# One score table for sixteen sequences, FFN rows normalised on ScalarE, and new instruction lists

## Chip, cores and metric

One core of one Trainium2 chip. The metric is the device time of one execution in microseconds (us). TensorE is called PE in the profile, VectorE DVE, ScalarE ACT, GpSimd POOL, SyncE SP.

## The reference, cut to what matters

```python
# x: 16 sequences of 128 tokens; emb: 32 levels x 256; FFN 256 -> 1024 -> 256
levels = scan(lvl = clip(lvl + is_open - is_close, 0, 31))
h = emb[levels] * 0.15
h = h + attention(layernorm(h))          # 16 query heads, 4 key heads, head size 16
Wq1, Wq2 = quantize(W1), quantize(W2)    # clip(round(W / (mean(abs(W)) + eps)), -1, 1)
h = h + relu(layernorm(h) @ Wq1.T + b1) @ Wq2.T + b2
```

A token's row depends only on its level and its sequence, so the kernel computes 32 rows for each of the 16 sequences (512 rows) and spreads them to the 2048 tokens at the end. In the attention each level counts as often as it occurs in the sequence.

## The kernel before

All is in `level_tower`, one hand-written list of instructions per engine, tied by semaphores; the order of each list is the order of the calls at its end. The 512 rows are four groups (NG = 4) of four sequences (BG = 4), 128 rows each.

The front part compares the tokens, scans the levels of all sequences (L561), turns them into a one-hot `oh` (L571) and counts (`cnt`, L573), normalises the 32 table rows (`xn1`, L553), and projects them to keys (L809, L812) and queries (L816, L820). Queries and keys are held as a rounded part and a remainder (`qs`, `khi`, `klo`). Absent levels get a large negative number (`neg`, `cabs`).

For each group, `scores` (L840 to L842) computes queries by keys with absent levels masked, VectorE takes maxima (L623) and splits them (L629, L633), PE transposes them (`max_t`, L850), `scores_t` computes the scores in the other orientation (L856, L857), `less_max` (L864) subtracts the maxima, ScalarE takes exponentials, one instruction per sequence (`exps`, L416), `context` (L872) multiplies with the counted values `voc` (GpSimd, L350), VectorE divides (L638, L643), `context_t` (L878) transposes, `ctx_out` (L425) copies in four pieces, `out_proj` (L887) projects, and `add_table` (L657) adds the residual. Row statistics follow (L661, L665, L669); GpSimd raises the variance to the power -0.5 (`rs2`, L362), and `norm_rows` (L673, VectorE) normalises the rows, which are transposed (`rows_t`, L893) and split (`x_hi` L429, `x_lo` L677).

Beside that the FFN weights become -1, 0 or 1: magnitudes with their sums (L392), signs (L396 on ScalarE for W1, L355 on GpSimd for W2), the threshold and the products (`ternary`, L619, 8 instructions of 512 columns), transposes (`weights_t`, L925) and copies (`weights_out`, L403, L405).

The FFN runs over two halves of 256 rows and eight blocks of hidden units: `ffn1` (L943), `hidden` (L439, L441 on ScalarE), `hidden_lo` (L684, L688 on VectorE), `ffn2` (L958) into two banks, `final` (L693), then `spread` (L977) by the one-hot, copies (`result`, L446, L698) and the output transfers (L325). `warm_up` (L787) runs matmuls on zeros at the start.

## Time and profile before

| | us |
|---|---|
| median of 2 runs (59.21 to 60.05) | 59.63 |
| the profiled execution | 59.16 |
| its span, first to last instruction | 57.4 |

The mean granted TensorE clock over the span is 0.944 of full speed. Times within the trace are counted from the start of the span.

### The profile page before, as it was taken

The numbers are of one execution on the slowest core, as the hardware profiler recorded it, in microseconds if no ns is written. First come the engines' busy times: TensorE is split into PE (matmuls) and PEld (weight loads), VectorE is DVE, ScalarE is ACT, GpSimd is POOL, SyncE is SP. The second block draws the span as 40 slices with busy tenths as digits, with TensorE's granted clock in tenths as the row PEclk, the third lists the DMA queues.
The fourth block names the chain that finished last, engine by engine and source line by source line (L and its number), as shares of the span: only waits on it lengthen the run. The fifth ranks groups of instructions, "written<-read, shape, count | busy, mean of one in ns | idle before, by whom it ended". The sixth has DMA issues, their size and how long they took to land.

```text
span 57.4 us, 1108 instructions
## 1 busy us (share of the span) xinstructions
PE 50.4 (88%) x354; PEld 38.7 (67%) x354; DVE 44.0 (77%) x135; ACT 36.5 (64%) x97; POOL 16.5 (29%) x26
## 2 busy tenths in 40 slices
PE   1999999999999999999679999899999999998100
PEld 0332598656577979687458899699996979974000
DVE  1799797685999995669999999999965989427200
ACT  1826419990288948995999498789954897008000
POOL 5423000199999950000940008700000000000000
PEclk9999999558999999999999999999999999999955
DMA  0369699965200000000000000000000086600793
GB/s 0 84 185 212 154 366 420 380 192 132 91 10 0 6 11 0 6 0 0 0 0 0 0 0 0 11 0 0 0 0 0 0 303 209 211 19 0 248 345 138
DMA packets 4495, 5.36 MB, mean 93 GB/s; under 512 B 985, under 2 KB 3978, under 8 KB 4490
## 3 DMA queue, kind: packets, MB, share of 16 engines
q1 hardware_dynamic: 4458, 5.28, 28.7%
q8 instruction: 3, 0.05, 0.4%
q14 instruction: 2, 0.02, 0.1%
q10 hardware_dynamic: 32, 0.01, 0.1%
HBM read 3.19 MB, written 2.10 MB: 92 GB/s over the span
## 4 chain that ended last, share of the span: by engine, by line
PE 62%; DVE 21%; ACT 6%; issue 4%; DVEq 0%
PE psmisc L958 12%; PE psg L787 9%; PE pswt L943 9%; PE psg L977 5%; DVE tern L619 5%; ACT cT L425 4%; PE psg L872 3%; PE psg L864 3%; DVE xn L673 3%; DVE hl L688 2%; PE psg L887 2%; DVE hq L657 2%; DVE st L661 2%; PE psg L840 2%; PE psg L816 2%
## 5 line engine op out<-in xcount | busy, mean ns | idle before, releaser
L439 ACT ACTIVATE hr<-pswt,b1c 128x256 f32<-128x256 f32 x16 | 7.4, 476 | 2.0 <-PE pswt L943 1.8
L958 PE MATMUL psmisc<-w2T,hh 128*128 128x256 f32 x32 | 8.2, 290 | 0.0
L958 PE MATMUL psmisc<-w2T,hl 128*128 128x256 f32 x32 | 8.0, 282 | 0.0
L688 DVE TENSOR_TENSOR hl<-hr,hh 128x256 fp32r<-128x256 f32 x16 | 7.0, 452 | 1.2 <-ACT hh L441 0.7
L355 POOL TENSOR_SCALAR sg<-w 128x1024 bf16<-128x1024 f32 x2 | 7.2, 3624 | 0.0
L943 PE MATMUL pswt<-xhi,w1T 128*128 128x256 f32 x32 | 6.9, 295 | 0.0
L943 PE MATMUL pswt<-xlo,w1T 128*128 128x256 f32 x32 | 6.4, 280 | 0.0
L958 PEld LDWEIGHTS psmisc<-w2T,hh 128*128 128x128 f32 x32 | 6.0, 188 | 0.3 <-issue 0.3
L787 PE MATMUL psg<-warm 128*128 128x512 bf16 x11 | 5.1, 626 | 1.2 <-DVE tiny L517 1.2
L958 PEld LDWEIGHTS psmisc<-w2T,hl 128*128 128x128 f32 x32 | 6.0, 189 | 0.0
L619 DVE SCALAR_TENSOR_TENSOR tern<-aw,thr,sg 128x512 bf16<-128x512 f32 x8 | 5.6, 738 | 0.0
L392 ACT ACTIVATE aw<-w 128x1024 f32<-128x1024 f32 x4 | 4.2, 1052 | 1.9 <-DMA w<-in_L_ffn_W_dram 1.8
L943 PEld LDWEIGHTS pswt<-xhi,w1T 128*128 128x128 f32 x32 | 5.0, 189 | 0.4 <-ACT hr L439 0.3
L425 ACT ACTIVATE cT<-psg 64x128 f32<-64x128 f32 x16 | 4.3, 269 | 1.1 <-PE psg L878 0.8
L943 PEld LDWEIGHTS pswt<-xlo,w1T 128*128 128x128 f32 x32 | 4.9, 188 | 0.0
L362 POOL TENSOR_TENSOR rs<-ve,mhalf 128x2 f32<-128x2 f32 x2 | 1.6, 780 | 11.5 <-DVE ve L669 11.5
L416 ACT ACTIVATE et<-psg,cabs 128x128 f32<-128x128 f32 x16 | 4.6, 366 | 0.3 <-PE psg L864 0.2
L446 ACT ACTIVATE aw<-psg 128x256 f32<-128x256 f32 x6 | 2.0, 384 | 4.2 <-PE psg L977 4.2
L887 PE MATMUL psg<-wo,cT 128*128 128x256 f32 x16 | 4.3, 392 | 0.2 <-ACT cT L425 0.2
L350 POOL TENSOR_TENSOR voc<-vo,cpos 128x272 f32<-128x272 f32 x4 | 2.5, 660 | 6.5 <-DVE cabs L602 6.5
L872 PEld LDWEIGHTS psg<-voc,et 128*128 128x128 f32 x32 | 3.9, 193 | 0.1
L872 PE MATMUL psg<-voc,et 128*128 128x68 f32 x32 | 3.9, 270 | 0.0
(135 smaller groups left out, 111.7 us busy)
## 6 DMA issues: line engine op xcount, KB each, us to landing
w<-in_L_ffn_W_dram SPq DMA_DIRECT2D x4, 512.0 KB, 6.1
out_dram<-aw SPq DMA_DIRECT2D x8, 256.0 KB, 2.6
wq<-in_L_attn_Wq_dram SPq DMA_DIRECT2D x1, 256.0 KB, 2.8
wo<-in_L_attn_Wo_dram SPq DMA_DIRECT2D x4, 64.0 KB
emb<-in_L_tok_level_emb_dram SPq DMA_DIRECT2D x1, 128.0 KB
bo_bc<-in_L_attn_bo_dram SPq DMA_DIRECT2D x1, 128.0 KB, 7.9
b_bc<-in_L_ffn_b_dram SPq DMA_DIRECT2D x1, 128.0 KB, 6.5
wk<-in_L_attn_Wk_dram SPq DMA_DIRECT2D x1, 64.0 KB, 2.0
```

Of the source, the lines that this page charges most:

```text
L355: nc.gpsimd.tensor_scalar(sg[:, 1, i * 1024:(i + 1) * 1024], halves(1, i), 0.0, 0.5, ALU.is_ge, ALU.subtract).then_inc(g_sgn, 1)
L392: nc.scalar.activation(aw[:, w, i * 1024:(i + 1) * 1024], halves(w, i), ACT.Abs, accum_out=asum[:, 2 * w + i:2 * w + i + 1]).then_inc(a_ab ...
L416: nc.scalar.activation(et[:, g, b, :], psg[g][:, b * P:(b + 1) * P], ACT.Exp, bias=cabs[:, n:n + 1]).then_inc(a_exp, 1)
L425: nc.scalar.activation(dst[:, c], src[:, a], ACT.Copy).then_inc(a_cT, 1)
L439: nc.scalar.activation(hr[:, n % NHR, :], pswt[n % 2][:, 0:RH], ACT.Relu, bias=b1c[:, j:j + 1]).then_inc(a_hr, 1)
L619: V.scalar_tensor_tensor(tern[:, w, c], aw[:, w, c], thr[:, w:w + 1], sg[:, w, c], ALU.is_gt, ALU.mult).then_inc(v_tern, 1)
L688: V.tensor_tensor(hl[:, n, :], hr[:, n % NHR, :], hh[:, n, :].bitcast(F32), ALU.subtract).then_inc(v_hl, 1)
L787: mm(psg[0][:, :], warm[:, 0:P], warm[:], start=True, stop=True)
L872: ins = mm(psg[g][:, b * VW:(b + 1) * VW], et[:, g, b, :], voc[:, g * BG + b, :], start=True, stop=True)
L887: ins = mm(psg[g][:, 0:D], cT[:, g, e].rearrange("p b l -> p (b l)"), wo[:, e, :], start=(e == 0), stop=(e == H2 - 1))
L943: ins = mm(pswt[n % 2][:, 0:RH], w1T[:, j, k, :], part[:, k, HALF * h:HALF * (h + 1), :].rearrange("p g n -> p (g n)"), start=(m == 0 and ...
L958: ins = mm(psmisc[r][:, 0:D], part[:, n, r * P:(r + 1) * P], w2T[:, j, :], start=(j == 0 and m == 0), stop=(j == FC - 1 and m == 1))
```

## The change

- The tokens are read three times (one copy per bracket kind, 48 rows), so that one comparison and one subtraction serve; a matmul (`drops`) adds the three, and the level scan reads its result from PSUM. `wqh` becomes 128 columns wide, so two matmuls per half of the model width serve for the queries. The key bias is added by VectorE, the query bias by one early matmul. ScalarE copies the rounded query parts (`query_hi`).
- One score table of 128 x 128 is computed (`scores`). Two scans along levels give running maxima from above and from below (`prefix_max`), two transposes and two matmuls with one-hots of each sequence's highest and lowest level (`top`, from `ends`) give the maxima of all sequences at once (`maxima`); `max_hi` and `max_parts` split them. `gone` and `seln` mask absent levels inside `scores_t` by a third matmul. `less_max` runs once for all four groups.
- `exps` is one instruction per group, without a bias. `ctx_out` is one instruction; `context_t` writes its pieces in the order of the projection by eight matmuls of 64 rows and columns.
- The signs are taken by GpSimd (first half of W1) and VectorE (the other three). GpSimd also makes `xT4`, `rep` and `sel`.
- `norm_rows` moves to ScalarE, as scale `rs2` and bias `mr2`; GpSimd computes `mr2`, minus the mean times `rs2`.
- `keep_warm` puts matmuls of 256 columns on zeros into PE's list. The lists of PE, VectorE and ScalarE are in a new order. In the FFN part of VectorE's list only `add_table(2)` stands ahead of the first two `hidden_lo`; the statistics of the last two groups follow them. The numbers of FFN instructions stay.

The diff, cut to its core ("..." where lines are left out):

```diff
             sp.dma_start(wq[:], Wq.rearrange("(c p) n -> p c n", p=P)).then_inc(d_wq, 16)
-            sp.dma_start(bk1[:], bk.unsqueeze(0)).then_inc(d_bk, 16)
-            sp.dma_start(brow[:], bq.unsqueeze(0)).then_inc(d_bq, 16)
+            sp.dma_start(bkc[:], bk.unsqueeze(0).unsqueeze(2).to_broadcast([2, KVD, 1])).then_inc(d_bk, 16)
...
-            nc.gpsimd.memset(mxr[:].bitcast(F32), 0.0).then_inc(c_misc, 1)
+            pool.wait_ge(a_xT1, 1)
+            nc.gpsimd.tensor_copy(xT4[:], xT1[:].unsqueeze(2).to_broadcast([P, KC, BG, L])).then_inc(g_xT4, 1)
+            pool.wait_ge(c_pnum, 1)
+            nc.gpsimd.tensor_scalar(rep[:], jlev[:], pnum[:, 0:1], None, ALU.is_equal).then_inc(c_rep, 1)
+            nc.gpsimd.tensor_scalar(sel[:].rearrange("p (n l) -> p n l", l=L), jdx[:].unsqueeze(2).to_broadcast([P, GB, L]),
+                                    pnum[:, 3:4], -1.0, ALU.is_equal, ALU.mult).then_inc(c_sel, 1)
+
+            pool.wait_ge(d_w1[0], 16)
+            nc.gpsimd.tensor_scalar(sg[:, 0, 0:1024], halves(0, 0), 0.0, 0.5, ALU.is_ge, ALU.subtract).then_inc(g_sgn, 1)
 
             pool.wait_ge(v_vo, 2)
-            pool.wait_ge(v_cpos, 2)
+            pool.wait_ge(v_cpos, 1)
             for g in range(NG):
                 bs = slice(g * BG, (g + 1) * BG)
                 nc.gpsimd.tensor_tensor(voc[:, bs, :], vo[:].unsqueeze(1).to_broadcast([P, BG, VW]),
                                         cpos[:, bs].unsqueeze(2).to_broadcast([P, BG, VW]), ALU.mult).then_inc(g_voc, 1)
 
...
+                pool.wait_ge(g_rs2, h + 1)
+                for g in gs:
+                    nc.gpsimd.tensor_scalar(mr2[:, g:g + 1], mv2[:, g, 0:1], rs2[:, g:g + 1], -1.0, ALU.mult, ALU.mult).then_inc(g_mr2, 1)
...
+            def query_hi(i):
+                act.wait_ge(p_q, 1)
+                c = slice(64 * i, 64 * i + 64)
+                nc.scalar.activation(qs[c, :].rearrange("p (a e l) -> p a e l", a=2, e=2)[:, :, i, :],
+                                     psg[3][c, 0:2 * L].rearrange("p (a l) -> p a l", a=2), ACT.Copy).then_inc(a_qhi, 1)
+
+            def prefix_out():
+                act.wait_ge(p_pmT, 1)
+                nc.scalar.activation(pmT[:].rearrange("p v n -> p (v n)"), psmisc[0][:, 0:2 * P], ACT.Copy).then_inc(a_pmT, 1)
+
+            def max_hi():
+                act.wait_ge(p_max, 1)
+                nc.scalar.activation(mhi[:], psmisc[1][:, 0:P], ACT.Copy).then_inc(a_mhi, 1)
...
+            def exps(g):
+                act.wait_ge(p_et, 1)
+                nc.scalar.activation(et[:, g].rearrange("p b n -> p (b n)"), psg[g][:, :], ACT.Exp).then_inc(a_exp, 1)
...
-                        dst = cT[64 * a:64 * a + 64, g].rearrange("p e (b c) l -> p c e b l", c=2)
-                        nc.scalar.activation(dst[:, c], src[:, a], ACT.Copy).then_inc(a_cT, 1)
+                nc.scalar.activation(cT[:, g].rearrange("p e b l -> p (e b l)"), psg[g][:, 0:D], ACT.Copy).then_inc(a_cT, 1)
+
+            def norm_rows(g):
+                act.wait_ge(g_mr2, g + 1)
+                nc.scalar.activation(xn2[:, g, :], hq[:, g, :], ACT.Identity, bias=mr2[:, g:g + 1], scale=rs2[:, g:g + 1]).then_inc(a_xn2, 1)
...
+            def level_scan():
+                dve.wait_ge(p_drop, 1)
+                dve.wait_ge(c_clip, 2)
+                V.tensor_tensor_scan(lev[:], pswt[1][0:B, 0:2 * S], clip[:], 0.0, ALU.subtract, ALU.max).then_inc(v_lev, 1)
...
+            def key_blocks():
+                dve.wait_ge(c_bm, 2)
+                dve.wait_ge(p_k, 1)
+                dve.wait_ge(d_bk, 16)
+                V.scalar_tensor_tensor(ktm[:].rearrange("p (k l) -> p k l", k=KV),
+                                       psmisc[1][:, 0:L].unsqueeze(1).to_broadcast([P, KV, L]), bkc[:, 0:1],
+                                       km[:].unsqueeze(2).to_broadcast([P, KV, L]), ALU.add, ALU.mult).then_inc(v_ktm, 1)
...
+            def level_onehot(i):
+                dve.wait_ge(p_lev, 1)
+                V.tensor_scalar(oh[:, 2 * i:2 * i + 2, :].rearrange("p g s -> p (g s)"), pswt[0][:, 256 * i:256 * (i + 1)], pnum[:, 0:1],
+                                None, ALU.is_equal).then_inc(v_oh, 1)
+
...
+            def top_onehot(i):
+                dve.wait_ge(p_ends, 1)
+                dve.wait_ge(c_row, 1)
+                V.scalar_tensor_tensor(top[:, i, :].rearrange("p (n k) -> p n k", k=KV),
+                                       pswt[1][:, i * P:(i + 1) * P].rearrange("p (n k) -> p n k", k=KV),
+                                       pnum[:, 0:1] if i == 0 else pm64[:, 0:1], bm[:].unsqueeze(1).to_broadcast([P, P // KV, KV]),
+                                       ALU.is_equal, ALU.mult).then_inc(v_top, 1)
+
+            def prefix_max(i):
+                dve.wait_ge(p_s, 1)
+                dve.wait_ge(c_reset, 3)
+                V.tensor_tensor_scan(pmx[:, i, :], reset[:, i, :], psmisc[1][:, 0:P], ABSENT, ALU.add, ALU.max).then_inc(v_pmx, 1)
...
+            def max_parts():
+                dve.wait_ge(c_row, 2)
+                dve.wait_ge(a_mhi, 1)
+                V.scalar_tensor_tensor(ms[:], mhi[:].bitcast(F32), lowrow[:, 0:1], psmisc[1][:, 0:P], ALU.mult, ALU.add).then_inc(v_ms, 1)
+
+            def signs(w, i):
+                dve.wait_ge((d_w1, d_w2)[w][i], 16)
+                V.tensor_scalar(sg[:, w, i * 1024:(i + 1) * 1024], halves(w, i), 0.0, 0.5, ALU.is_ge, ALU.subtract).then_inc(v_sgn, 1)
...
             def ternary(w, q):
                 dve.wait_ge(v_thr, w + 1)
-                dve.wait_ge((a_sgn, g_sgn)[w], q // 2 + 1)
+                if w == 0 and q < 2:
+                    dve.wait_ge(g_sgn, 1)
+                else:
+                    dve.wait_ge(v_sgn, 2 * w + q // 2)
                 c = slice(512 * q, 512 * q + 512)
                 V.scalar_tensor_tensor(tern[:, w, c], aw[:, w, c], thr[:, w:w + 1], sg[:, w, c], ALU.is_gt, ALU.mult).then_inc(v_tern, 1)
...
+            def drops():
+                pe.wait_ge(v_drop, 1)
+                pe.wait_ge(c_seld, 1)
+                mm(pswt[1][0:B, 0:2 * S], seld[:], drop[:], start=True, stop=True).then_inc(p_drop, 1)
...
+            def keys():
+                pe.wait_ge(a_xT1, 1)
+                pe.wait_ge(a_wk, 1)
+                for k in range(KC):
+                    ins = mm(psmisc[1][:, 0:L], wk[:, k].rearrange("p r n -> p (r n)"), xT1[:, k, :], start=(k == 0), stop=(k == KC - 1))
+                ins.then_inc(p_k, 1)
+
+            def query_bias():
+                pe.wait_ge(c_two, 1)
+                pe.wait_ge(d_bq, 16)
+                mm(psg[3][:, 0:2 * L], bq2[:], two[:], start=True, stop=False, skip_group_check=True)
+
+            def queries():
+                pe.wait_ge(a_xT1, 1)
+                pe.wait_ge(a_wqh, KC)
+                for a in range(2):
+                    for k in range(KC):
+                        ins = mm(psg[3][:, a * L:(a + 1) * L], wqh[:, k, a, :], xT1[:, k, :], start=False, stop=(k == KC - 1),
+                                 skip_group_check=True)
+                ins.then_inc(p_q, 1)
...
+            def scores():
+                pe.wait_ge(v_klo, 1)
+                pe.wait_ge(v_qlo, 2)
+                mm(psmisc[1][:, 0:P], qs[:], khi[:], start=True, stop=False)
+                mm(psmisc[1][:, 0:P], qs[:], klo[:], start=False, stop=True).then_inc(p_s, 1)
...
+            def maxima():
+                pe.wait_ge(a_pmT, 1)
+                pe.wait_ge(v_top, 2)
+                for i in range(2):
+                    ins = mm(psmisc[1][:, 0:P], top[:, i, :], pmT[:, i, :], start=(i == 0), stop=(i == 1))
+                ins.then_inc(p_max, 1)
...
             def scores_t(g):
-                pe.wait_ge(v_mx, g + 1)
                 rhs = qs[:].unsqueeze(1).to_broadcast([P, BG, P])
                 mm(psg[g][:, :], khi[:], rhs, start=True, stop=False)
-                mm(psg[g][:, :], klo[:], rhs, start=False, stop=True)
-
-            def less_max(g):
-                pe.wait_ge(a_ms, g + 1)
+                mm(psg[g][:, :], klo[:], rhs, start=False, stop=False)
                 if g == 0:
-                    pe.wait_ge(c_sel, 2)
+                    pe.wait_ge(c_seln, 1)
+                    pe.wait_ge(v_gone, 1)
+                mm(psg[g][:, :], gone[:], seln[:, g * BG:(g + 1) * BG].unsqueeze(2).to_broadcast([P, BG, P]), start=False, stop=True)
+
+            def less_max():
+                pe.wait_ge(v_ms, 1)
+                pe.wait_ge(c_sel, 1)
                 for b in range(BG):
-                    ins = mm(psg[g][:, b * P:(b + 1) * P], sel4[:, b * P:(b + 1) * P], ms[:, g, :], start=False, stop=True,
-                             skip_group_check=True)
+                    for g in range(NG):
+                        q = slice(L * g, L * (g + 1))
+                        ins = mm(psg[g][:, b * P:(b + 1) * P], sel[q, b * P:(b + 1) * P], ms[q, :], start=False, stop=True,
+                                 skip_group_check=True)
                 ins.then_inc(p_et, 1)
...
+            drops()
+            keep_warm(7, psg[0])
+            query_bias()
+            table_t()
+            keep_warm(4, psg[0])
+            keys()
+            queries()
+            keep_warm(7, psg[0])
+            levels_out()
+            keep_warm(1, psg[0])
+            scores()
+            scores_t(0)
+            scores_t(1)
+            level_ends()
+            scores_t(2)
+            prefix_t()
+            values()
+            maxima()
             abs_total(0)
-            max_t(1)
-            scores_t(0)
-            less_max(0)
-            max_t(2)
-            scores_t(1)
-            scores_t(2)
-            less_max(1)
-            less_max(2)
-            max_t(3)
+            counts()
+            scores_t(3)
+            less_max()
+            keep_warm(5, psmisc[0])
+            weights_t(0)
             context(0)
             context(1)
-            scores_t(3)
             context_t(0)
-            less_max(3)
+            weights_t(1)
             context_t(1)
-            context(2)
             out_proj(0)
             out_proj(1)
+            weights_t(2)
+            context(2)
+            abs_total(1)
+            weights_t(3)
+            keep_warm(1, psmisc[0])
             context(3)
-            weights_t(0)
-            abs_total(1)
+            rows_t(0)
             context_t(2)
-            weights_t(1)
-            weights_t(2)
+            rows_t(1)
             context_t(3)
-            rows_t(0)
-            rows_t(1)
             out_proj(2)
-            weights_t(3)
-            out_proj(3)
             ffn1(0, 0)
             ffn1(0, 1)
+            keep_warm(2, psmisc[0])
+            ffn1(0, 2)
...
```

## Rows read from the trace of the kernel before

**Rows 1.** The page: busy time, share of the span and instructions by engine.

```profile
PE 50.4 (88%) x354; PEld 38.7 (67%) x354; DVE 44.0 (77%) x135; ACT 36.5 (64%) x97; POOL 16.5 (29%) x26
```

**Rows 2.** The chain that ended last, in order: start, length, engine, tile, line.

```profile
7.77 1.05 PE psg L816 x16
...
11.32 0.43 PE psg L841
...
15.87 0.24 PE psg L857
...
17.86 1.03 PE psg L864 x8
...
24.52 1.15 PE psg L887 x4
...
31.45 1.32 DVE tern L619 x2
...
34.74 0.42 DVE hl L688
...
47.59 3.60 PE psmisc L958 x30
...
53.29 0.42 DVE aw L698
```

**Rows 3.** Busy us by stretch: PE, PEld, DVE, ACT, POOL, clock, DMA share, GB/s.

```profile
11.00:12.00 1.00, 1.00 (x4) 0.39 (x4) 1.00 (x3) 1.00 (x2) 0.79 (x2) 0.50 0.87 292
...
14.00:15.00 1.00, 0.91 (x4) 0.30 (x3) 1.00 (x6) 0.00 (x0) 1.00 (x1) 1.00 0.30 101
...
18.30:32.80 14.50, 13.34 (x99) 11.16 (x98) 12.63 (x33) 11.72 (x38) 4.82 (x4) 1.00 0.01 2
...
34.40:51.20 16.80, 16.55 (x146) 15.16 (x144) 13.35 (x37) 11.52 (x30) 2.29 (x3) 1.00 0.19 64
```

**Rows 4.** Timeline, start and length: first exponentials, first context copies of ScalarE.

```profile
17.14 1.11 ACT L416 ACTIVATE et<-psg,cabs 128x128 f32<-128x128 f32 x4
...
21.62 1.16 ACT L425 ACTIVATE cT<-psg 64x128 f32<-64x128 f32 x4 [0.85 <-PE psg L878]
```

**Rows 5.** Timeline of VectorE in the front part.

```profile
2.29 0.47 DVE L529 TENSOR_SCALAR selb<-jdx,pnum 16x512 bf16<-16x512 int32 x1
...
4.51 0.40 DVE L553 TENSOR_SCALAR xn<-emb,mv,rs 32x256 f32<-32x256 f32 x1
...
5.14 0.68 DVE L561 TENSOR_TENSOR_SCAN lev<-sc 16x256 bf16<-16x256 f32 x1
...
6.00 0.21 DVE L564 TENSOR_SCALAR identb<-ridx 128x128 bf16<-128x128 int32 x1
...
9.74 0.28 DVE L592 TENSOR_TENSOR qs<-psg,qs 64x128 fp32r<-64x128 f32 x1
...
11.37 0.65 DVE L605 TENSOR_SCALAR ident<-ridx 128x128 bf16<-128x128 int32 x1
```

**Rows 6.** Timeline of PE: the first spread, in 8 records.

```profile
43.71 0.71 PE L977 MATMUL psg<-fin,oh 32*128 32x256 f32 x8
```

**Rows 7.** Line 673: durations in ns, least, median and most.

```profile
L673 DVE TENSOR_SCALAR xn<-hq,mv,rs x4: 401/820/827, 27.9 to 37.0; 128x256 f32<-128x256 f32 x4
```

**Rows 8.** Groups of instructions, shapes apart: busy us, mean ns, idle before.

```profile
L439 ACT ACTIVATE hr<-pswt,b1c 128x256 f32<-128x256 f32 x16 | 7.4, 476 | 2.0 <-PE pswt L943 1.8
L355 POOL TENSOR_SCALAR sg<-w 128x1024 bf16<-128x1024 f32 x2 | 7.2, 3624 | 0.0
...
L403 ACT ACTIVATE w1T<-pswt 128x512 fp32r<-128x512 f32 x4 | 2.3, 605 | 0.6 <-PE pswt L925 0.6
```

**Rows 9.** DMA issues: KB each, us from issue to landing.

```profile
b1c<-in_L_ffn_b_dram SPq DMA_DIRECT2D x1, 4.0 KB, 6.8
```

677 lines of the change are left out of this document (335 added, 342 removed).

## Prediction

> **What bounds the kernel now.** I read three views, in this order, and the last of them twice. First the busy shares [rows 1]: TensorE is busy for 88% of the span and VectorE for 77%, so no engine is free enough that work can be given to it unseen, and shares alone don't say which one sets the end. Second the chain of work that ended last, in order of time [rows 2]. It goes through the two small projections (L816), the score matmuls of the first orientation (L840 to L842), those of the second (L856, L857), the subtraction of the row maxima (L864), the output projection (L887), then for a long stretch through VectorE (L619: signs times threshold; L657 to L688), and from 37 us on almost wholly through TensorE's FFN matmuls (L943, L958) until 51.19; the last copy starts at 53.29. Third, busy time by stretch [rows 3]: between 18.3 and 32.8 VectorE is busy 12.63 of 14.50 us and sets the pace; between 34.4 and 51.2 TensorE is busy 16.55 of 16.80 us. So there are three stages with three limits: a chain of short dependent steps up to the first exponential (17.14, [rows 4]); VectorE up to its last threshold instruction, which ends at 32.77; TensorE up to 51.2. Behind that come 6.2 us of last spread, copies and output transfers that the edit leaves as they are. Then the granted clock in the same rows [rows 3]: 0.50 from 11 to 12, that is 1.2 GHz, back at 1.00 (2.4 GHz) from 14 on. Ahead of the fall TensorE ran short matmuls of 32 to 128 columns only; a 512-column score matmul took 0.43 us at the low level and 0.24 at the high one [rows 2].
>
> The profiled execution took 59.16 us with a span of 57.4, so 1.76 us lie outside the span; the median of the two timed runs, 59.63, is 0.8% above it. I sum against the profiled execution.
>
> **Stage A, up to the first exponential (before 17.14).** Scores no longer are computed twice per group with absent levels added. One 128x128 table is computed (2 matmuls), scanned twice, and the maximum over the levels that occur is picked by two more matmuls; this works because the levels that occur in a sequence are a contiguous run.
> - Table normalised: before from 4.51 to 4.91 [rows 5]. VectorE now has about nine more short constants ahead of it and the wide selb too, but six compare instructions fewer; I take +0.3. The level scan reads its input from a matmul (drops) and ends near 5.9, before 5.82.
> - Keys and queries: the bias matmuls (L812, L820) are replaced by a column in VectorE's instruction and one early matmul. Weights become 128 columns wide, so 8 records stand for 16. After the table at 5.2 come the rest of keep_warm, two transposes and ScalarE's copy, so the transposed table is there near 6.6; with 1.05 us for L816 as the measure for queries [rows 2] and half of it for keys, queries end near 8.3. The hi/lo split moves partly to ScalarE: two short copies and two subtractions of 0.28 [rows 5], so both parts are there at 9.35, where before they ended at 10.02.
> - Table scores 0.4, to 9.8. On VectorE behind it, in list order: end columns 0.35, two half one-hots 0.4 each, two scans. A scan of 256 took 0.68 [rows 5]; one of 128 lies between 0.3 and 0.68, I take 0.45 because most of it is per element. So 11.35; counts and the two top one-hots bring it to 12.6. TensorE does scores_t of three groups meanwhile (9 matmuls of 0.24), transposes, value matmuls, and at 13.4 the maxima (0.55). ScalarE copies (0.3), VectorE combines (0.3): 14.55. Behind the waiting maxima stand, on TensorE, abs_total(0), counts and scores_t(3); they fill the gap until 14.9.
> - less_max: 16 short matmuls. L864 took 0.13 each [rows 2], together 2.1; the new ones use 32 rows each in turn and write different banks, as spread does, where 8 records of twice the width took 0.71 us [rows 6]. Bounds 0.7 and 2.1; I take 1.0, as the shape is nearest to spread's.
> The first exponential then starts at 15.9: **−1.2 us**. The clock needs the 19 added keep_warm matmuls ahead of the scores; I take them at the high level, hidden behind copies.
>
> **Stage B, VectorE up to the last threshold instruction (before 18.30 to 32.77, 14.5 us).** It starts at 15.1, as threshold and values are ready while less_max still runs. Off VectorE: norm_rows (0.82 each, [rows 7]), the maxima work that still ran at 18 and the waits in the stretch (1.87 us idle in [rows 3]). On to it: three of the four sign blocks of 128x1024. Their price isn't in the trace on VectorE: 512 elements of a like form took 0.47 [rows 5], so 0.8 for 1024 if half is fixed, 1.1 under interference; the POOL form took 3.62 [rows 8], the upper bound of all. One lies in stage A, two (1.6) here. Net: 14.5 − 1.6 (norm) − 1.2 (of the waits) + 1.6 (signs) + 0.6 (POOL's rs2 and the new mr2, then ScalarE) = 13.9, so it ends at 29.0: **−3.8 us**. ScalarE is not in the way: a group's exponentials were 4 instructions in 1.11 us [rows 4], now one of 128x512, for which the copy L403 gives 0.6 [rows 8]; ctx_out was 4 in 1.16 [rows 4], now one of about 0.4. Over four groups that is about 2.0 and 3.0 us less on ScalarE, the signs leave it as well, and 4 normalisations are added, at 0.48 (L439, one column operand, [rows 8]) plus about 0.1 for the second column operand: 0.57 each. The barrier, where no exponential starts before all maxima are in, costs nothing against this.
>
> Here a rule of the Trainium skill speaks against the change. The trace shows 0.40 for the normalisation of a group on VectorE when nothing disturbs it, 0.82 where GpSimd works beside it [rows 7]. The Trainium skill (ScalarE: Activation LUTs, Rules for kernel authors) says to give multiplications and additions to VectorE, which is faster per element. By that rule the move loses 0.17 us per group, 0.3 on the chain, and the time would be 54.9 without it; by the row beside GpSimd, which is the state it has here since mr2 and hb run then, it gains.
>
> **Stage C and D, the FFN.** Before, the row statistics of two groups and a cast stood between 32.77 and the first subtraction of hidden_lo at 34.74 [rows 2]. Now only one add_table (0.4) and the cast (0.3) do, the rest follows two hidden_lo: 29.7, **−5.0 us**. From the same point, 0.3 ahead of it (34.4 before, 29.4 now), TensorE had 16.8 us of packed work [rows 3]; ffn1(0, 3) and out_proj(3), 1.0 us, now fall behind this point too, so 17.8 us, and the last FFN matmul ends at 47.2: **−4.0 us**. VectorE has 13.35 us there before [rows 3], now about 1.2 less for two norm_rows, 1.2 more for statistics: it isn't the limit. Tail unchanged, 6.2: span 53.4, and 53.4 + 1.76 = **55.2 us**.
>
> Transfers: bk is now read as 128 single elements, bq in 16-element runs, x three times. Fetching small pieces is bounded by b1c, 6.8 us to landing in full traffic [rows 9]; from its issue near 2.1 that would be 8.9, 1.8 us late for the keys. At its place in the queue little is ahead of it, so I take 0 and keep 1.8 for the range.
>
> **Rivals.**
> 1. The clock stays low in the scores or falls in the gaps of stage B. For: the fall at 10 us came after small matmuls [rows 3], and the stretch from 16 to 26 now has less TensorE work in nearly the same time. Against: it stayed at 1.00 from 14 on before, and keep_warm fills gaps. Price: 12 wide matmuls at 0.43 for 0.24 are 2.3 us: 57.5. The Trainium skill (TensorE: Matmul & The Clock Gate, Part 4) adds that transposes don't count as busy in the same way, which would make it likelier; the 18.3:32.8 row, full of transposes, stood at 1.00.
> 2. Stages overlap better than I sum: signs at 0.65 (0.3), scans at 0.3 (0.3), less_max at 0.7 (0.3), no wait left in stage B (0.7), the detour of the normalisation hidden (0.6): 2.2 less, 53.0.
> 3. The gain is given back at the FFN. Its order is new; TensorE's list has weights_t(4) and (5), which need VectorE's last threshold instruction, ahead of ffn1(0, 3). With TensorE idle there for 1.8 us that later packing can't win back, and bk 1.8 us late, it is 58.8, no measurable change. Against: the packed 16.55 of 16.80 us before [rows 3].
> 4. Slower: GpSimd holds VectorE. GpSimd now works almost without pause from 6.5 to 17.7 (sel, one sign block, voc). A VectorE instruction took 0.65 beside it and a like one 0.21 without [rows 5]. At 0.44 each, 12 held instructions eat the gain of 4.0 and 1.2 more, 15 make 61.8. For: some 35 VectorE instructions lie there. Against: most read PSUM or run below 0.3, and only a few of those in the trace of before were held.
>
> **How the numbers follow.** My forecast (53.2 to 56.4) has 0.62, rival 1 (56.4 to 58.4) 0.17, rival 2 (below 53.2) 0.07, rival 3 (within 2%, which is about what a measurement of this kernel can tell from no change) 0.08, rival 4 0.06. So faster 0.86, same 0.08, slower 0.06. The range takes my own and most of rival 1: 53.2 to 58.0; that leaves out all of rivals 2 to 4 and holds about 0.78.
>
> **What would show it.** In the profile after: clock at full in slices 7 to 9; first exponential near 15.9; 16 less_max matmuls in about 1.0 us; sign blocks on VectorE near 0.8; last threshold instruction ending near 29.0; TensorE packed from 29.4 to 47.2; ScalarE's normalisation at 0.57. A low clock in the score stage, keys waiting on bk, VectorE instructions of double length beside GpSimd, or gaps on TensorE in the FFN would make me wrong.

## The result, and the profile after

The changed kernel takes 58.51 us (median of 11 runs, 57.89 to 59.02); the kernel before, run beside it, 59.98 (10 runs). The ratio is 0.975 with a 95% interval of 0.9686 to 0.9814: a gain of 1.5 us, where I had forecast 4.4 (59.63 to 55.2). The gain is clear of zero, but whether it is above 2% is not: the interval holds 0.98. 58.5 lies outside my range of 53.2 to 58.0. The profiled execution took 58.31 us with a span of 56.5. Some executions of every kernel here fall in a slower state, which the ratios leave out and the medians hold; the profiles of no_sel and best below are of that kind.

The page of the changed kernel, shares and granted clock, answers to [rows 1]:

```profile
PE 48.8 (86%) x416; PEld 38.5 (68%) x416; DVE 41.9 (74%) x140; ACT 31.2 (55%) x73; POOL 19.8 (35%) x36
...
PEclk9999999999999999999999999999999999999999
```

VectorE and ScalarE lost 2.1 and 5.3 us of work, and the clock no longer falls. Now busy time by stretch (columns as in [rows 3]):

```profile
14.00:17.00 3.00, 3.00 (x35) 2.15 (x33) 2.14 (x9) 0.84 (x3) 0.75 (x1) 1.00 0.25 82
17.00:25.00 8.00, 7.03 (x82) 6.34 (x82) 7.30 (x19) 5.82 (x13) 3.01 (x4) 1.00 0.01 3
25.00:27.30 2.30, 1.22 (x15) 1.08 (x12) 1.92 (x8) 0.66 (x2) 1.99 (x4) 1.00 0.00 0
27.30:30.00 2.70, 2.70 (x39) 2.16 (x40) 1.82 (x4) 2.05 (x5) 0.91 (x2) 1.00 0.02 6
30.00:50.60 20.60, 20.60 (x176) 18.81 (x174) 15.03 (x45) 14.65 (x36) 3.11 (x5) 1.00 0.15 52
...
18.30:31.60 13.30, 11.71 (x135) 10.07 (x134) 11.34 (x31) 7.91 (x18) 4.61 (x7) 1.00 0.01 2
```

From 27.30 on, the first transpose of normalised rows, TensorE has not one gap until 50.60. Just ahead of it lies a stretch in which it is half idle (1.22 of 2.30 us). So the kernel is a chain up to 27.30 and a full TensorE behind it. What the chain waits for stands in the timeline, all engines, in order of time (start, length, engine, line, tile):

```profile
7.84 0.75 DVE L628 TENSOR_SCALAR above<-jlev,ends 16x128 f32<-16x128 int32 x1
10.11 0.95 DVE L623 TENSOR_SCALAR endx<-sele,ends 16x128 bf16<-16x128 bf16 x2
13.76 0.68 DVE L703 TENSOR_SCALAR sg<-w 128x1024 bf16<-128x1024 f32 x1
14.18 0.66 PE L962 MATMUL psmisc<-pmT,top 128*128 128x128 f32 x4
15.72 0.67 PE L980 MATMUL psg<-ms,sel 32*128 32x128 f32 x16
16.07 0.75 DVE L720 SCALAR_TENSOR_TENSOR tern<-aw,thr,sg 128x512 bf16<-128x512 f32 x1
16.25 3.76 POOL L392 TENSOR_TENSOR voc<-vo,cpos 128x272 f32<-128x272 f32 x4 [2.78 <-DVE vo L694]
16.44 1.57 ACT L456 ACTIVATE et<-psg 128x512 f32<-128x512 f32 x3 [1.28 <-PE psg L980]
17.32 1.14 DVE L720 SCALAR_TENSOR_TENSOR tern<-aw,thr,sg 128x512 bf16<-128x512 f32 x1
25.21 1.04 POOL L400 TENSOR_TENSOR rs<-ve,mhalf 128x2 f32<-128x2 f32 x1 [5.20 <-DVE ve L756]
26.34 0.50 POOL L404 TENSOR_SCALAR mr<-mv,rs 128x1 f32<-128x1 f32 x2
26.64 1.09 ACT L464 ACTIVATE xn<-hq,mr,rs 128x256 f32<-128x256 f32 x2 [1.90 <-POOL mr L404]
27.30 0.44 PE L1012 MATMUL psg<-identf,xn 128*128 128x128 f32 x2 [1.08 <-ACT xn L464]
28.18 0.42 DVE L760 TENSOR_TENSOR xlo<-psg,xhi 128x256 fp32r<-128x256 f32 x1 [1.18 <-ACT xhi L468]
```

The single costs came out near or below their forecasts: less_max 0.67 for 16 (forecast 1.0), a sign block 0.68 (0.8), three exponentials 1.57 (1.8), two normalisations on ScalarE 1.09 (1.14). But the ternary of 17.32 takes 1.14 beside GpSimd's `voc`, against 0.75 for the one before it. The groups of instructions, as in [rows 8]:

```profile
L720 DVE SCALAR_TENSOR_TENSOR tern<-aw,thr,sg 128x512 bf16<-128x512 f32 x8 | 6.5, 840 | 0.0
...
L392 POOL TENSOR_TENSOR voc<-vo,cpos 128x272 f32<-128x272 f32 x4 | 3.8, 968 | 2.8 <-DVE vo L694 2.8
```

The eight ternaries average 840 ns.

The chain of work that ended last, where the FFN begins:

```profile
27.73 0.61 PE psg L997 x16
...
28.71 0.61 PE psg L997 x16
29.32 1.06 PE psg L1006 x4
30.39 0.96 PE pswt L1064 x8
31.34 0.23 PE psmisc L884 x2
31.58 0.65 PE pswt L1064 x4
32.23 0.54 PE psg L1046 x8
32.77 0.53 PE pswt L1064 x4
33.30 0.86 PE psg L1006 x4
```

The first FFN matmul starts at 30.03 (31.61 before), yet an output projection (0.86, out_proj(3)) and two keep-warm matmuls (0.23) now stand behind it; and the last FFN matmul ends at 50.60, only 0.6 earlier than before. Counted from the first row transpose, other work was added: `context_t(2)` and `context_t(3)` (L997, 0.61 each), which stood ahead of the row transposes before, stand behind the first one now, and so do the two keep-warm matmuls. One weights transpose went the other way, and gaps of 0.56 us that TensorE had there before are gone (21.86 of 22.42 us busy then, 23.30 of 23.30 now).

Three lengths therefore describe each profile: the start of the first exponential, from there to the first row transpose, and from there to the end of the last FFN matmul. All are read from the timelines (us):

| kernel | first exponential | to first row transpose | to last FFN matmul | span |
|---|---|---|---|---|
| before | 17.14 | 11.63 | 22.42 | 57.4 |
| changed | 16.44 | 10.86 | 23.30 | 56.5 |
| no_pool_sign | 16.41 | 10.86 | 23.31 | 56.5 |
| one_voc | 16.20 | 10.27 | 23.31 | 55.7 |
| norm_dve | 16.58 | 10.70 | 23.92 | 57.1 |
| no_sel | 17.74 | 10.85 | 23.31 | 57.8 |
| rs_each | 16.73 | 10.30 | 23.56 | 56.5 |
| less_ffn2 | 16.91 | 10.85 | 22.64 | 56.3 |
| no_keep | 18.10 | 13.74 | 23.32 | 61.0 |
| keep_front | 16.38 | 13.37 | 23.33 | 59.0 |
| values_early | 16.88 | 10.67 | 23.32 | 56.8 |
| tern_first | 16.92 | 10.85 | 23.32 | 57.0 |
| best | 17.17 | 10.12 | 23.33 | 56.5 |
| fewer_warm | 16.24 | 10.86 | 23.31 | 56.3 |
| best_fewer | 16.12 | 10.12 | 23.31 | 55.4 |

Profiled against profiled, the change gives 0.70 up to the first exponential and 0.77 up to the transposes, and loses 0.88 behind them; the tail is 0.3 shorter (6.2 to 5.9). That makes the 0.9 between the spans. The rest of the measured 1.5 lies in the choice of executions: the profiled one of before (59.16) is 0.8 below its median, that of the changed kernel 0.2. Executions of the kernel before that were timed beside the experiments give a hint of why. Those of 59.2 us have a mean granted clock of 0.944 to 0.946, as the profiled one has; those of 59.6 to 60.1 have 0.917 to 0.932. The changed kernel's stay at 0.974 or above. A longer stretch at 1.2 GHz would fit, but no trace of such an execution shows it.

The first column scatters by 0.5 where the list up to there is unchanged (16.38 in keep_front, 16.92 in tern_first), the other two by 0.02, so edits are best read from these two. The scatter has one place: the seven keep-warm matmuls at 5.01 took 1.02 to 1.67 us from one profile of this list to the next, and the transposes of the table wait behind them. From those transposes to the first exponential eleven of the profiles agree again, 10.15 to 10.19 us.

### The profile page after: what moved, and what is told of

Its sections match the earlier page's. It is cut to its first block, busy times and chain, and to the rows that moved or that the text cites. A ratio compares the mean times of both kernels' runs of the same rounds, so it can differ in the third digit from the quotient of the medians.

```text
span 56.5 us, 1236 instructions
## 1 busy us (share of the span) xinstructions
PE 48.8 (86%) x416; PEld 38.5 (68%) x416; DVE 41.9 (74%) x140; ACT 31.2 (55%) x73; POOL 19.8 (35%) x36
## 4 chain that ended last, share of the span: by engine, by line
PE 67%; DVE 16%; issue 5%; ACT 3%; POOL 2%; DVEq 0%; POOLq 0%
PE pswt L1064 15%; PE psmisc L1079 14%; PE psg L880 6%; PE psg L1006 5%; DVE tern L720 5%; PE psg L1098 5%; PE psg L997 4%; PE psg L1012 3%; PE psg L884 2%; PE psg L1046 2%; POOL rs L400 2%; PE psg L967 2%; DVE hq L744 1%; DVE st L748 1%; DVE above L628 1%
## 5 line engine op out<-in xcount | busy, mean ns | idle before, releaser
L771 DVE TENSOR_TENSOR hl<-hr,hh 128x256 fp32r<-128x256 f32 x16 | 6.3, 423 | 0.7 <-ACT hh L480 0.3
L720 DVE SCALAR_TENSOR_TENSOR tern<-aw,thr,sg 128x512 bf16<-128x512 f32 x8 | 6.5, 840 | 0.0
L392 POOL TENSOR_TENSOR voc<-vo,cpos 128x272 f32<-128x272 f32 x4 | 3.8, 968 | 2.8 <-DVE vo L694 2.8
L880 PE MATMUL psg<-warm 128*128 128x512 bf16 x8 | 3.6, 631 | 1.2 <-DVE tiny L547 1.2
L386 POOL TENSOR_SCALAR sg<-w 128x1024 bf16<-128x1024 f32 x1 | 3.6, 3648 | 0.0
L776 DVE TENSOR_TENSOR fin<-psmisc,hb 128x256 f32<-128x256 f32 x4 | 1.7, 422 | 2.6 <-PE psmisc L1079 2.6
L781 DVE COPY aw<-psg 128x256 f32<-128x256 f32 x7 | 2.7, 418 | 1.1 <-PE psg L1098 1.1
```

The lines of the kernel that those rows point to most:

```text
L386: nc.gpsimd.tensor_scalar(sg[:, 0, 0:1024], halves(0, 0), 0.0, 0.5, ALU.is_ge, ALU.subtract).then_inc(g_sgn, 1)
L392: nc.gpsimd.tensor_tensor(voc[:, bs, :], vo[:].unsqueeze(1).to_broadcast([P, BG, VW]), cpos[:, bs].unsqueeze(2).to_broadcast([P, BG, VW]), ...
L720: V.scalar_tensor_tensor(tern[:, w, c], aw[:, w, c], thr[:, w:w + 1], sg[:, w, c], ALU.is_gt, ALU.mult).then_inc(v_tern, 1)
L771: V.tensor_tensor(hl[:, n, :], hr[:, n % NHR, :], hh[:, n, :].bitcast(F32), ALU.subtract).then_inc(v_hl, 1)
L880: mm(bank[:, :], warm[:, 0:P], warm[:], start=True, stop=True)
```

## The experiments

### What the normalisation on ScalarE is worth: norm_dve

```diff
-                act.wait_ge(g_mr2, g + 1)
-                nc.scalar.activation(xn2[:, g, :], hq[:, g, :], ACT.Identity, bias=mr2[:, g:g + 1], scale=rs2[:, g:g + 1]).then_inc(a_xn2, 1)
...
+                dve.wait_ge(g_rs2, g // HALF + 1)
+                V.tensor_scalar(xn2[:, g, :], hq[:, g, :], mv2[:, g, 0:1], rs2[:, g:g + 1], ALU.subtract, ALU.mult).then_inc(a_xn2, 1)
```

(called in VectorE's list behind normalise(2) and hidden_lo(0, 3); GpSimd's `mr2` goes)

> The changed kernel with the row normalisation back on VectorE and without the bias computed by GpSimd. Theory detour: the way rs2 (1.04 us), bias (0.28), ScalarE (0.59) costs 0.3 to 0.6 us against rs2 and VectorE, so the first split rows (x_lo of group 0 at 28.18 in the changed kernel) come up to 0.5 earlier and the time falls by 0.3 to 0.5. Rival: VectorE is the fuller engine there, each normalisation beside GpSimd costs it 0.8, the last threshold instruction (31.49) ends 0.5 later and the time rises by 0.3 to 0.8.

Measured: 58.74, ratio 0.9857 (0.9698 to 1.0016), an interval that holds the changed kernel's 0.975, so the reading goes by the lengths. The timeline of norm_dve:

```profile
26.44 1.52 DVE L749 TENSOR_SCALAR xn<-hq,mv,rs 128x256 f32<-128x256 f32 x2
36.41 1.57 DVE L749 TENSOR_SCALAR xn<-hq,mv,rs 128x256 f32<-128x256 f32 x2
...
38.37 0.39 PE L1076 MATMUL psmisc<-w2T,hh 128*128 128x256 f32 x1 [0.53 <-DVE hl L764]
```

For the first two groups VectorE is no worse: 10.70 against 10.86 up to the transposes, as `mr2` is saved. The move pays in the second pair: 1.57 us of VectorE hold up a subtraction of `hidden_lo`, and TensorE stands idle for 0.53 us for it ahead of a second-layer matmul, its one gap there: 23.92 against 23.30. So the move is worth about 0.5 us, by another way than I had it. It is not the rival's way either: the last threshold instruction ends at 31.89 for 31.58, and TensorE, full since 27.28, has no gap from that. The rule that I weighed (ScalarE: Activation LUTs, Rules for kernel authors, in the Trainium skill: multiplications and additions go to VectorE) holds for the first pair by 0.16 us and fails for the second by 0.6.

### GpSimd beside VectorE: no_pool_sign, one_voc, no_sel

no_pool_sign leaves GpSimd's sign block out; the two ternaries that use it read VectorE's block instead:

```diff
-            nc.gpsimd.tensor_scalar(sg[:, 0, 0:1024], halves(0, 0), 0.0, 0.5, ALU.is_ge, ALU.subtract).then_inc(g_sgn, 1)
...
-                    dve.wait_ge(g_sgn, 1)
+                    dve.wait_ge(v_sgn, 1)
...
```

> The changed kernel without GpSimd's sign block of 128x1024 (3.65 us from 9.82); the first two threshold products take the signs of the other half of W1, so the block is left out and the output differs. Theory holds: VectorE's end columns (0.95 for two) go back to 0.45, the first one-hot starts 0.5 us earlier, the first exponential (16.44) comes 0.3 to 0.5 earlier, time minus 0.3 to 0.5. Rival (holds don't lie on the path): first exponential unchanged within 0.1, time unchanged.

Measured: 58.53, ratio 0.9816 (0.9666 to 0.9966). The two end columns take 0.41 instead of 0.95, but the first exponential is at 16.41 (16.44), and 10.15 behind the table's transposes where it was 10.16. The rival is right: this hold is covered, as TensorE's own list is busy without a gap from 11 to 17.

one_voc computes the product of values and counts for the first group alone, and all groups use it:

```diff
+                if g > 0:
+                    continue
                 nc.gpsimd.tensor_tensor(voc[:, bs, :], vo[:].unsqueeze(1).to_broadcast([P, BG, VW]),
...
```

> The changed kernel in which GpSimd multiplies values by counts for the first group only, and all groups use that result (three of four products left out, output differs). Theory holds: the threshold products that ran beside it (1.06 and 1.14) fall to 0.74, the reciprocal of group 0 (19.43) starts about 0.7 earlier, the FFN starts 0.7 earlier and the time falls by 0.6 to 0.8. Rival: the products keep their length because two SBUF operands take that long, and only context(1) moves: time minus 0 to 0.2.

Measured: 57.64, ratio 0.9679 (0.9566 to 0.9793). The timeline of one_voc:

```profile
16.00 1.07 POOL L394 TENSOR_TENSOR voc<-vo,cpos 128x272 f32<-128x272 f32 x1 [2.77 <-DVE vo L696]
17.08 1.40 DVE L722 SCALAR_TENSOR_TENSOR tern<-aw,thr,sg 128x512 bf16<-128x512 f32 x2
```

Two ternaries take 1.40 where they took 2.11 to 2.19, and the row transposes come 0.59 nearer (10.27). So this hold is on the path and costs 0.6 us. (The edit also spares `context` its wait for the later products; the ternaries alone are 0.8 shorter, so the hold is enough to account for it.) The Trainium skill (SBUF — State Buffer, Who interferes with whom) says that a VectorE instruction with two inputs in SBUF contends with a GpSimd instruction that reads SBUF; both ternary and `voc` are of these kinds, and the trace agrees.

no_sel replaces GpSimd's comparison that makes `sel` by an early fill with 0, so that the maxima are not subtracted:

```diff
+            nc.gpsimd.memset(sel[:].bitcast(F32), 0.0).then_inc(c_sel, 1)
...
-            nc.gpsimd.tensor_scalar(sel[:].rearrange("p (n l) -> p n l", l=L), jdx[:].unsqueeze(2).to_broadcast([P, GB, L]),
-                                    pnum[:, 3:4], -1.0, ALU.is_equal, ALU.mult).then_inc(c_sel, 1)
```

> The changed kernel with GpSimd's 2.0 us selection matrix (128x512, from 7.84) replaced by a fill with zeros far ahead (so the maxima aren't subtracted; output differs). Theory holds: the comparison of levels beside it (0.75) falls to 0.27, the split of keys and queries ends 0.4 to 0.5 earlier, the scores start at 9.8 for 10.22, and the end moves by as much: span minus 0.3 to 0.5. Rival: TensorE's list or ScalarE sets the scores' start, span unchanged within 0.15.

Measured: 59.17, ratio 0.9874 (0.9771 to 0.9977), a miss. In this profile the table's transposes come at 7.21 for 6.28: the fill (2.69, 0.51 us) meets VectorE's constants, VectorE's difference of the tokens comes at 4.72 for 3.96, and the seven keep-warm matmuls take 1.56. Behind them the comparison does fall to 0.27 as expected, but the sign block now starts at 9.13, and two tiny instructions of VectorE that took 0.21 together take 1.05 beside it:

```profile
9.34 1.05 DVE L615 SCALAR_TENSOR_TENSOR ends<-ends 16x1 f32<-16x1 f32 x2
```

So one hold was traded for another, and the scores start 4.30 behind the transposes for 3.94. What the hold beside `sel` is worth stands in norm_dve, whose list is the changed kernel's up to there. There the two met the other way round:

```profile
8.19 0.27 DVE L617 TENSOR_SCALAR above<-jlev,ends 16x128 f32<-16x128 int32 x1
```

The instruction behind it takes 0.58 for 0.34, and the scores start 3.70 behind the transposes for 3.94, the first exponential 9.96 for 10.16. So that hold is on the path, by 0.2 us in this one profile.

### The detour through GpSimd: rs_each

```diff
-                pool.wait_ge(v_ve2, (h + 1) * HALF)
-                nc.gpsimd.tensor_tensor(rs2[:, c], ve2[:, c], mhalf[:].to_broadcast([P, HALF]), ALU.pow).then_inc(g_rs2, 1)
...
                 for g in gs:
+                    pool.wait_ge(v_ve2, g + 1)
+                    nc.gpsimd.tensor_tensor(rs2[:, g:g + 1], ve2[:, g:g + 1], mhalf[:], ALU.pow).then_inc(g_rs2, 1)
...
```

> The changed kernel with GpSimd's power and bias computed group by group, as soon as that group's variance is there, not for two groups at once. In the changed kernel TensorE is idle 1.08 us up to 27.30 waiting for the first normalised rows and from there busy without a gap to 50.6. Theory chain: the first row transpose starts 0.6 to 0.9 earlier and the whole TensorE block behind it moves with it, span minus 0.5 to 0.9. Rival: VectorE's thresholds or the second group's rows hold the block, span minus 0 to 0.2.

Measured: 57.82, ratio 0.9677 (0.9598 to 0.9757). The timeline of rs_each, GpSimd:

```profile
25.13 0.85 POOL L400 TENSOR_TENSOR rs<-ve,mhalf 128x1 f32<-128x1 f32 x1 [4.85 <-DVE ve L754]
26.07 0.27 POOL L402 TENSOR_SCALAR mr<-mv,rs 128x1 f32<-128x1 f32 x1
26.30 0.55 POOL L400 TENSOR_TENSOR rs<-ve,mhalf 128x1 f32<-128x1 f32 x1
```

The first group no longer waits for the second: 10.30 against 10.86. That is the theory's mechanism at the low end of its size. In the second half the four short instructions make the rows later, and 0.26 goes back (23.56), so the block did not move whole. So the path up to 27.30 leads through VectorE's statistics, GpSimd (1.04 + 0.28) and ScalarE (0.6), not through VectorE's sum.

### TensorE's own work: less_ffn2

Leaves out the remainder matmuls of hidden blocks 3 and 4 (8 matmuls, 0.95 us):

```diff
+                    if m == 1 and j in (3, 4):
+                        continue
```

> The changed kernel with 8 of the 64 second-layer FFN matmuls left out (the remainder parts of hidden blocks 3 and 4 for all four groups; the output is a little less exact), that is 8 x 0.12 = 0.95 us of TensorE work. Theory TensorE-bound: from the first row transpose on the end follows TensorE's work one to one, span minus 0.9 to 1.0. Rival: VectorE's or ScalarE's hidden instructions set the pace, span minus 0 to 0.4.

Measured: 57.81, ratio 0.9657 (0.9554 to 0.9759); 22.64 against 23.30. 0.66 of the 0.95 us come back at the end, between theory and rival but nearer the theory: TensorE's amount of work sets this part in the main. Most of the rest is lost in two places of the chain of work that ended last: two row transposes take 0.37 for 0.25, and eight first-layer matmuls 1.07 for 0.94.

### The clock: before_warm, no_keep, keep_front

before_warm is the kernel before with twice three matmuls of 256 columns on zeros, ahead of the queries and behind them:

```diff
+            for _ in range(3):
+                mm(psg[0][:, 0:256], warm[:, 0:P], warm[:, 0:256], start=True, stop=True)
```

> The kernel before with only six more matmuls of 256 columns on zeros (three between the key and the query projections, three behind the queries), 0.64 us of TensorE work at 2.4 GHz. Theory clock: the granted clock stays at 1.00 in the scores, the wide score matmuls take 0.24 and not 0.43, and the time falls by 0.6 to 1.2 us, most of what the whole change gave. Rival: the clock falls all the same and the six cost 0.3 to 0.6 us.

Measured: 61.18, ratio 1.0264 (1.0136 to 1.0392). Busy time and clock by stretch in before_warm, TensorE alone (busy, clock, DMA share, GB/s):

```profile
9.00:11.00 2.00, 2.00 (x22) 0.80 1.01 411
...
15.00:17.00 2.00, 2.00 (x6) 0.50 0.10 33
17.00:19.00 2.00, 2.00 (x14) 0.99 0.00 0
```

Theory and rival both missed. The six did not keep the clock up: it fell about where it had, near 10, with TensorE busy without a gap. And they cost 1.6 us and not the rival's 0.3 to 0.6, as the clock came back only at 17, where it had been back by 14 [rows 3]. Why the low stretch grew is open. So is what the kernel before would gain from as many and as well placed ones as the changed kernel has; no run tried it.

no_keep leaves all 27 keep-warm matmuls out of the changed kernel (`-            keep_warm(7, psg[0])` and its like):

> The changed kernel without any of its 27 keep_warm matmuls. Theory clock: without them the granted clock falls in the score stage as in the kernel before, the wide matmuls take 0.43 for 0.24, and the span (56.5) grows by 1.0 to 2.0 us. Rival: the clock stays at 1.00, as the redesign itself leaves no run of short matmuls long enough, and the span falls by 0.2 to 0.5 us.

Measured: 64.19, ratio 1.0555 (1.0446 to 1.0664). The same view of no_keep:

```profile
5.00:7.00 2.00, 0.98 (x9) 1.00 0.78 179
...
9.00:11.00 2.00, 1.36 (x4) 0.50 0.98 393
...
17.00:19.00 2.00, 1.05 (x18) 1.00 0.02 6
...
23.00:25.00 2.00, 2.00 (x21) 0.50 0.00 0
```

Two falls to 1.2 GHz, the first behind a stretch in which TensorE was busy 0.98 of 2 us, the second between 21 and 23, with a stretch of 1.05 of 2 us ahead of it. The theory had the fall, at less than half its price. The rest of the change, without these matmuls, is 5.6% slower than the kernel before; they are worth 4.8 us (0.0805 of 59.9), and so more than the whole gain.

keep_front keeps the 19 ahead of the scores and drops the eight behind:

```diff
             less_max()
-            keep_warm(5, psmisc[0])
             weights_t(0)
...
-            keep_warm(1, psmisc[0])
...
-            keep_warm(2, psmisc[0])
```

> The changed kernel with 19 of its 27 keep-warm matmuls: the eight behind the scores (five ahead of the transposed maxima's wait, one and two behind the maxima) are left out. Theory 'only the stretch of projections needs them': granted clock 9 in all slices, first exponential 16.1 to 16.4 (0.1 to 0.3 earlier), ratio 0.970 to 0.976. Rival 'the idle stretch about the scans and the maxima also lowers the clock': a second low stretch begins about 22 to 24 us, as in the kernel with none of them, where two low stretches cost 5 us; that would give 1.5 to 3 us more, ratio 1.00 to 1.02.

Measured: 61.55, ratio 1.0263 (1.0175 to 1.0351). The same view of keep_front:

```profile
15.00:17.00 2.00, 1.33 (x19) 1.00 0.22 69
17.00:19.00 2.00, 1.56 (x16) 0.96 0.05 14
19.00:21.00 2.00, 2.00 (x22) 0.50 0.00 0
```

The rival holds: eight matmuls (0.72, 0.27 and 0.23 us in the changed kernel) prevent a fall that costs 3 us (2.5 between the profiles). It lengthens the middle column alone, 13.37 for 10.86.

### Orders that should start the FFN earlier: values_early, tern_first, best

values_early, in VectorE's list (and counts() ahead of maxima() in TensorE's):

```diff
+            values()
             max_parts()
             threshold(0)
-            values()
...
```

> The changed kernel with two moves in its lists: on TensorE the matmul of the counts goes ahead of the two of the maxima, and on VectorE the copies of the values and counts go ahead of the max's rounded part, so that GpSimd's products of values and counts (four, 968 ns each in the changed kernel) start earlier and cover less of the first ternaries of w1. Theory 'the start of FFN hangs on VectorE's chain from the first ternary on, and the holds beside GpSimd cost 0.8 of it': 0.3 to 0.6 us less than the changed kernel, ratio to the kernel before 0.965 to 0.970; the ternaries of 1.06 and 1.14 us shorten, the max's rounded part comes up to 0.5 us later (15.26 to 15.7) and takes some of it back. Rival 'the first exponential starts everything behind it': the exponentials come 0.3 to 0.5 us later than 16.44 and the whole with them, ratio 0.98 to 0.985.

Measured: 58.17, ratio 0.9728 (0.964 to 0.9816). The middle column gains 0.19 (10.67): `voc` now takes 2.88 for four and starts before the ternaries, but the first ternary still takes 1.10. That is less than the theory's 0.3 to 0.6. The first exponential at 16.88 looks like the rival's, but it is 10.18 behind the table's transposes, as in the other profiles: the rival is wrong.

tern_first:

```diff
+            ternary(1, 0)
             x_lo(0)
-            ternary(1, 0)
```

> The changed kernel with VectorE's first ternary of w2 ahead of the first low part of FFN's input, in the 1.18 us in which VectorE otherwise waits for ScalarE's high part. Theory 'FFN starts when the second low part and the weights' transposes are there, so its start follows VectorE's chain': the ternaries of w2 end 0.7 us earlier and FFN's first matmul, at 30.03 in the changed kernel, comes at 29.5 to 29.8; 0.2 to 0.5 us less in the whole, ratio 0.967 to 0.972. Rival 'TensorE is full from the first row transpose (27.30) on, and its amount of work, not its order, sets the end': FFN's first matmul moves but the end stays within 0.2 us of the changed kernel, ratio 0.973 to 0.978.

Measured: 58.75, ratio 0.982 (0.9754 to 0.9885). The timeline of tern_first, VectorE:

```profile
27.40 1.15 DVE L720 SCALAR_TENSOR_TENSOR tern<-aw,thr,sg 128x512 bf16<-128x512 f32 x1
28.66 0.42 DVE L760 TENSOR_TENSOR xlo<-psg,xhi 128x256 fp32r<-128x256 f32 x1
```

The idle 1.18 us of VectorE are filled and nothing is gained (10.85 and 23.32). The rival is right, though the ratio came out above its 0.973 to 0.978, with an interval that reaches into it.

best joins these two with `rs2` and `mr2` group by group for the first half only:

```diff
+                    if h == 0:
+                        pool.wait_ge(v_ve2, g + 1)
+                        nc.gpsimd.tensor_tensor(rs2[:, g:g + 1], ve2[:, g:g + 1], mhalf[:], ALU.pow).then_inc(g_rs2, 1)
...
```

> The changed kernel with three edits together: GpSimd's reciprocal root and negative mean group by group for the first two groups only (the second two jointly, as they are), the counts and values early on TensorE and VectorE, and the first ternary of w2 ahead of the first low part. If the start of FFN is what all three act on and the amounts add (0.3 to 0.5, 0.3 to 0.6, 0.2 to 0.5): 0.8 to 1.4 us less than the changed kernel, ratio 0.952 to 0.962, FFN's first matmul at 28.8 to 29.3 instead of 30.03. Rival 'TensorE's work behind the first row transpose sets the end': the row transposes move by 0.5 to 0.9 and the end by that alone, ratio 0.960 to 0.967.

Measured: 57.88, ratio 0.9664 (0.9599 to 0.9728). The middle column is 10.12, the sum of the parts (10.86 − 0.56 − 0.19 is 10.11), and the last is 23.33. The row transposes moved and the end moved by that alone: the rival again.

### Why the score stage starts late: fewer_warm, best_fewer

```diff
             drops()
-            keep_warm(7, psg[0])
+            keep_warm(3, psg[0])
             query_bias()
```

> The changed kernel with three instead of seven keep-warm matmuls behind the drops. In the changed kernel the seven take 1.07 us from 5.01 on (1.54 and 1.67 in two other profiles of the same list) and the transposes of the table wait behind them until 6.28, while the table is normalised at 5.62. Theory 'the score stage begins late because real matmuls stand behind keep-warm ones': the transposes start at 5.65 to 5.9, the first exponential moves from 16.44 to 15.9 to 16.1, and the whole by 0.4 to 0.9 less (it also takes the scatter between profiles away), ratio 0.960 to 0.969. Rival 'the clock needs them': the granted clock falls to 0.5 to 0.6 for a stretch within 7 to 16 us and the whole comes 1.5 to 3 us later, ratio 1.00 to 1.025. Rival 'the projections wait for their weights': the queries' matmuls end at 8.4 as before and the ratio stays at 0.975.

best_fewer is best with the same edit:

> The three edits of the combined kernel and three instead of seven keep-warm matmuls behind the drops. If the start of the score stage is carried through to the start of FFN unchanged, as the profiles so far suggest (a list that starts 0.7 us later ends 0.7 us later), the gain of the combined kernel (0.7 us at equal start) and that of the earlier start (0.4 to 0.9) add: 1.1 to 1.6 us less than the changed kernel, ratio 0.948 to 0.958. Rival 'an earlier score stage meets w1, which is not there yet': the first ternaries stay at 16.1 and the ratio at 0.962 to 0.967. Rival of the clock: as in the other kernel, ratio 1.00 to 1.02.

Measured: fewer_warm ratio 0.9689 (0.9653 to 0.9726), best_fewer 0.9557 (0.9529 to 0.9584). The profiled executions took 58.12 and 57.22. The clock stayed up through the FFN in both. TensorE in the timeline of best_fewer:

```profile
5.01 0.58 PE L887 MATMUL psg<-warm 128*128 128x256 bf16 x3
...
5.94 0.26 PE L898 MATMUL psmisc<-identf,xn 32*128 32x32 f32 x2
```

In the changed kernel the transposes started at 6.28, in best at 6.98. So real work did stand behind keep-warm matmuls, and the time taken there arrives at the end in full: best_fewer differs from best by 1.05 in the first column, by 0.00 and 0.02 in the others, and by 1.1 in the span. That pair overstates it, as the seven took longest, 1.67, in best's profile. By the ratios the four are worth 0.6 us there and 0.4 in fewer_warm, whose interval overlaps the changed kernel's. best_fewer came out as its theory said, and fewer_warm at the edge of its own, as its transposes started at 6.08 and not by 5.9. best_fewer is the fastest kernel here: 4.4% under the kernel before, and its interval lies below that of the changed kernel.

## Why the prediction missed

**Direction and rival 4.** Faster was right. Rival 4 had a real mechanism, but of the holds looked at only those of the ternaries beside `voc` (0.6 us) and that of `above` beside `sel` (0.2) were on the path; the end columns beside the sign block cost nothing (no_pool_sign).

**Stage A: half right.** Forecast 15.9, measured 16.44. Keys and queries ended at 8.38 (8.3), less_max was 0.3 shorter than I took. But the scores began at 10.22, where I had both parts at 9.35. From the queries to there I had 1.05 us, and it took 1.84: the masks and the end levels stand ahead of VectorE's splits, and of them `above` took 0.75 beside GpSimd. The keep-warm matmuls did not make this miss, as keys and queries ended when forecast; but "hidden behind copies" was wrong, since fewer of them move the scores (9.88 and 10.03). My sum to 11.35 is 0.5 short (9.8 + 0.35 + 0.8 + 0.9 is 11.85), without effect, because I had TensorE's list set the maxima at 13.4. bk was no issue.

**Stage B: the wrong kind of sum.** I subtracted and added VectorE's work (13.9 us) and got 29.0 for the last threshold instruction; it ended at 31.58. Forecast start was 15.1, measured 16.07, which is 0.97 of the 2.6; the two held ternaries are 0.7 to 0.8; the rest is waiting. I took 1.2 us of waits out of the stretch; between 18.3 and 31.6 VectorE is still idle for 1.96, as the chain leads through TensorE, GpSimd and ScalarE there. tern_first shows that filling such a gap is worth nothing, rs_each that shortening the chain is worth 0.56 up to the row transposes.

**Stage C and D: the step that failed most.** I counted from the first subtraction of hidden_lo ("29.7, −5.0 us"), which came at 32.15, and laid TensorE's packed work behind it. But TensorE was packed from 31.6 already before (19.35 of 19.60 us busy), ahead of that subtraction at 34.74; moving the statistics behind it freed time on an engine for which TensorE had waited 0.25 us at most. The point that counts is the first row transpose: it gained 1.47 (28.77 to 27.30), and behind it TensorE has 0.88 more, mainly the two context transposes (1.22) that the new order put behind the wait for the rows. They are an open chance: TensorE is idle for 1.08 us ahead of 27.30, and the rows of `context_t(2)` are ready at 26.38, so with it ahead of the first row transpose up to 0.6 us could come back. That is an estimate from these rows; no run tried it.

I also took 1.0 us as what moves behind my point, where ffn1(0, 3) and out_proj(3) alone are 0.53 + 0.86, and 0.38 of ffn1(0, 2) and weights_t(4) and (5), 0.54, lay there too. With the 16.55 us of work that stood there before this makes 18.86, and 31.85 to 50.60 is 18.75.

From the first exponential to the last FFN matmul I had 31.3 us; before it was 34.05, after it is 34.16. All that I forecast behind the exponentials is missing: 2.9 of the 3.1 us by which the span was wrong, with 0.5 of stage A, less 0.3 of the tail.

**Rival 3** had the right place (the gain is given back at the FFN) and the wrong cause: no gap opened; work had been added to a full list. **Rival 1** named the clock as the danger; it stayed up, because of the 27 matmuls.

## What to carry to other kernels

Find the point from which the limiting engine has no gap any more, and measure that point to the end: filling the gaps of other engines behind it was worth nothing here (tern_first), loading them further still cost (0.6 us in norm_dve), and of the work taken off the full list two thirds came back (less_ffn2). Ahead of the point, follow the one chain through all engines and shorten its links; a sum of busy time on one engine does not tell its length. When a redesign thins TensorE's work, price the clock first: here 27 small matmuls were worth 4.8 us, and four too many, in front of real work, cost 0.4 to 0.6.

## What the runs showed that I had not expected

- Keep-warm matmuls work or harm by their place. Six added to the kernel before left the fall where it was and made the low stretch longer (back at 17 instead of before 14); eight removed behind the scores brought a low stretch from 19 to about 26. In both low stretches TensorE was busy all the time (2.00 of 2.00 us), and in before_warm ahead of the fall as well.
- Behind the first row transpose eleven kernels with different fronts agree within 0.03 us (23.30 to 23.33): a full TensorE list repeats exactly. Between these profiles the scatter comes from the first 7 us, from seven keep-warm matmuls that took 1.02 to 1.67.
- VectorE held by GpSimd: a comparison of 16x128 took 0.75 beside `sel`, and 0.27 in norm_dve, where the instruction behind it was held instead (0.58 for 0.34); a ternary 1.14 for 0.74 beside `voc`, and 1.15 beside `hb`. GpSimd pays too: `voc` took 968 ns on average beside the ternaries and 720 ahead of them.
